# First weight slices in parts, a low part moved in group 24, first batch's up products ahead of the last down products

**Trace summary.** The page is one execution under the profiler, slowest core; times in us unless marked ns, Lnnn a source line. Parts: engine busy times, 40 slices in busy tenths (PEclk is TensorE's granted clock), DMA queues, the critical chain, the costliest instruction groups (busy, mean ns, idle before and its releaser), DMA issues.

```text
span 1072.0 us, 13168 instructions
## 1 busy us (share of the span) xinstructions
PE 1063.9 (99%) x4753; PEld 881.3 (82%) x4753; DVE 598.1 (56%) x838; ACT 452.6 (42%) x868; POOL 542.0 (51%) x555
## 2 busy tenths in 40 slices
PE   9999999999999999999999999999999999999997
PEld 8888888888888888888888888888878888888886
DVE  4735344395565565566774445555885445545568
ACT  4624336353343333333454333343644433342664
POOL 0501154542243232332798667666997667753406
PEclk9999999999999999999999999999999999999999
DMA  7401010101223213112132221223934221123834
GB/s 276 139 1 40 1 40 20 40 0 45 74 73 123 100 73 108 36 34 65 60 109 84 84 84 66 83 84 140 354 121 167 84 79 55 64 69 147 294 79 157
DMA packets 62063, 100.50 MB, mean 94 GB/s; under 512 B 5680, under 2 KB 35376, under 8 KB 61488
## 3 DMA queue, kind: packets, MB, share of 16 engines
q1 hardware_dynamic: 61424, 98.62, 26.8%
q10 hardware_dynamic: 576, 1.05, 0.3%
HBM read 77.63 MB, written 22.02 MB: 93 GB/s over the span
## 4 chain that ended last, share of the span: by engine, by line
PE 92%; DVE 4%; POOL 3%; issue 1%; ACT 1%; DVEq 0%; ACTq 0%; POOLq 0%
PE bank L736 30%; PE bank L738 30%; PE bank L737 30%; DVE z L1522 1%; DVE stats L1516 1%; PE bank L793 1%; DVE c_T_f L1321 1%; POOL c_B_lo L568 1%; POOL left_c L568 0%; POOL left_x L568 0%; PE bank L762 0%; POOL c_T_lo L568 0%; DVE H_lo L1369 0%; DVE mean_var L1518 0%; POOL W_lo L568 0%
## 5 line engine op out<-in xcount | busy, mean ns | idle before, releaser
L1398 DVE TENSOR_TENSOR acc<-bank,acc 128x512 f32<-128x512 f32 x224 | 151.4, 687 | 88.9 <-PE bank L738 88.2
L736 PE MATMUL bank<-H_hi,W_hi 128*128 128x512 f32 x512 | 199.3, 389 | 0.7 <-POOL W_lo L568 0.7
L737 PE MATMUL bank<-H_lo,W_hi 128*128 128x512 f32 x512 | 199.2, 389 | 0.0
L738 PE MATMUL bank<-H_hi,W_lo 128*128 128x512 f32 x512 | 199.2, 389 | 0.0
L568 POOL TENSOR_TENSOR left_x<-rawX,left_x 128x256 fp32r<-128x256 f32 x144 | 126.8, 881 | 99.7 <-ACT left_x L992 99.7
L992 ACT ACTIVATE left_x<-rawX 128x256 fp32r<-128x256 f32 x144 | 58.0, 410 | 167.9 <-DMA rawX<-mW_dram 86.2
L1381 DVE TENSOR_TENSOR u_t<-bank,s_t 128x512 f32<-128x512 f32 x64 | 44.2, 690 | 131.8 <-PE bank L738 125.1
L736 PEld LDWEIGHTS bank<-H_hi,W_hi 128*128 128x128 f32 x512 | 96.1, 188 | 21.0 <-POOL W_lo L568 1.2
L738 PEld LDWEIGHTS bank<-H_hi,W_lo 128*128 128x128 f32 x512 | 96.1, 188 | 20.1
L737 PEld LDWEIGHTS bank<-H_lo,W_hi 128*128 128x128 f32 x512 | 96.1, 188 | 19.9
L736 PE MATMUL bank<-x_T_hi,left_x 128*128 128x512 f32 x256 | 99.6, 389 | 0.0
(11 more groups left out here) (195 smaller groups left out, 2309.0 us busy)
## 6 DMA issues: line engine op xcount, KB each, us to landing
rawX<-mW_dram SPq DMA_DIRECT2D x16, 512.0 KB, 3.9
rawC<-mW_dram SPq DMA_DIRECT2D x16, 512.0 KB, 5.0
W_raw<-mW_dram SPq DMA_DIRECT2D x16, 512.0 KB, 3.7
xT_raw<-xT_dram SPq DMA_DIRECT2D x4, 1024.0 KB, 8.3
x_raw<-x_dram SPq DMA_DIRECT2D x4, 1024.0 KB, 6.1
rawX<-cW_dram SPq DMA_DIRECT2D x8, 512.0 KB, 3.8
W_raw<-cW_dram SPq DMA_DIRECT2D x8, 512.0 KB, 3.7
out_dram<-z SPq DMA_DIRECT2D x16, 256.0 KB, 2.0
```

What stands on the lines that cost most here:

```text
L736: pe.matmul(tile, sh, mh, start=first_one and n == 0, stop=False, skip_group_check=joined_group)
L737: pe.matmul(tile, sh, ml, start=False, stop=False, skip_group_check=joined_group)
L738: last = pe.matmul(tile, sl, mh, start=False, stop=last_one and n == len(terms) - 1, skip_group_check=joined_group)
L1398: op = dve.tensor_tensor(dst, src, dst, ALU.add)
```

**Old kernel.**

| what | us |
|---|---|
| median of 3 runs | 1073.81 (1073.79 to 1074.4) |
| the profiled execution's own time | 1073.88 |
| its span | 1072.0 |
| busy: TensorE / VectorE / GpSimd / ScalarE | 1063.9 / 598.1 / 542.0 / 452.6 |
| granted TensorE clock, share of full speed | 0.999 |
| TensorE's wait for W_lo, in the second half of the groups (once) | 0.7 |
| 17 warm-up transposes, start and length | 1.46, 3.89 |
| first WqT slice's high part (ScalarE), start and length | 4.39, 0.63 |
| first product of the head, start | 5.17 |
| Sqrt table load on ScalarE (tail), start and length | 1040.72, 1.28 |
| one row scaling / square root / reciprocal in the tail | 0.72 / 0.29 / 0.16 |
| statistics of batch 1's first tile, start | 1047.51 |

**Reference program.**

```python
# layer 0: attention with folded weights, then two MLPs and a clip
q, k, v = x @ Wq, x @ Wk, x @ Wv
attn = softmax(einsum('btd,bTd->btT', q, k) * 512 ** -0.5)
attn_out = einsum('btT,bTd->btd', attn, v) @ Wp + bp
cms = gelu(attn_out @ cW1 + cb1) @ cW2 + cb2 + one_hot(codes)[:, None]
mod = gelu(concat([attn_out, cms]) @ mW1 + mb1) @ mW2 + mb2
y = clip(x + cms + mod, 0, 1)
# layer 1: one of three adapters per batch, then a layer norm
h = gelu(y @ W_down[stream] + b_down[stream])      # 512 -> 256
h = y + h @ W_up[stream] + b_up[stream]            # 256 -> 512
out = layernorm(h, eps=1e-5) * ln_w[stream] + ln_b[stream]
```

**Modification.** The first slices of WqT and WkT are loaded in parts over two queues (WkT's two halves, WqT's first 128 columns and the rest), and the later slices' issues are divided otherwise; 14 warm-up transposes stand in place of 17. In group 24 GpSimd makes W_lo after `sum_2` and ahead of left part 1. In the tail, `adapter_up(0)` comes ahead of `adapter_down(3)`; the up tiles of batches 0 to 2 have their transposes first, by fours, and then their four products; batch 2 uses the other four banks; VectorE centres batch 0 between the low parts of the last two GELUs and takes its reciprocals after them. ScalarE's order in the tail is as it was.

```diff
+        def tile_of(b, t):
+            return bank[4 * (b != 2) + t]
...
-        WARM = 17
+        WARM = 14
...
-            for k in range(KT):
+            sp.dma_start(WkT_raw[:, 0, V // 2:], WkT[0:P, V // 2:]).then_inc(WkT_loaded[0], 16)
+            sp.dma_start(WqT_raw[:, 0, 0:P], WqT[0:P, 0:P]).then_inc(WqT_loaded[0], 16)
+            sp.dma_start(WqT_raw[:, 1, :], WqT[P:2 * P, :]).then_inc(WqT_loaded[1], 16)
+            for k in range(2, KT):
+                sp.dma_start(WkT_raw[:, k, :], WkT[k * P:(k + 1) * P, :]).then_inc(WkT_loaded[k], 16)
                 sp.dma_start(WqT_raw[:, k, :], WqT[k * P:(k + 1) * P, :]).then_inc(WqT_loaded[k], 16)
...
                     for s, t in sets:
                         sum_2(s, t)
+                    if g == 24:
+                        second_lo(second_set(g))
                     for s, t in sets:
                         left_lo(s, t, 1)
...
-                if MOD0 < g < GROUPS - 1:
+                if MOD0 < g < GROUPS - 1 and g != 24:
                     second_lo(second_set(g))
...
-            pe.wait_ge(WqkT_hi_made, 1)
+            pe.wait_ge(WqT0_hi_made, 1)
             for m in range(KT):
+                if m == 1:
+                    pe.wait_ge(WqkT_hi_made, 1)
...
-                for t in range(TT):
-                    if b == 0:
-                        pe.wait_ge(summed, outputs(GROUPS - 1, 1, t))
-                    else:
-                        pe.wait_ge(centred, TT * (b - 1) + t + 1)
-                    tile = bank[4 + t]
-                    for k in range(KT):
-                        pe.matmul(tile[:, cols(k)], y[:, k, cols(t)], ident[:, :], start=k == 0, stop=False, is_transpose=True)
-                    if t == 0:
+                step = TT if b < B - 1 else 1
+                for t0 in range(0, TT, step):
+                    for t in range(t0, t0 + step):
+                        if b == 0:
+                            pe.wait_ge(summed, outputs(GROUPS - 1, 1, t))
+                        elif b == 2:
+                            pe.wait_ge(adapter_gelu_made, 2 * BT * B)
+                        elif b == 1:
+                            pe.wait_ge(centred, t + 1)
+                        elif b == 3:
+                            pe.wait_ge(centred, TT + t + 1)
+                        for k in range(KT):
+                            pe.matmul(tile_of(b, t)[:, cols(k)], y[:, k, cols(t)], ident[:, :], start=k == 0, stop=False, is_transpose=True)
+                    if t0 == 0:
                         pe.wait_ge(adapter_gelu_lo_made, BT * (b + 1))
-                    product(tile[:, :], [((gh[:, k, cols(t)], gl[:, k, cols(t)]), (uh[:, k, :], ul[:, k, :]))
-                                         for k in range(BT)], first_one=False).then_inc(up_filled, 1)
+                    for t in range(t0, t0 + step):
+                        product(tile_of(b, t)[:, :], [((gh[:, k, cols(t)], gl[:, k, cols(t)]), (uh[:, k, :], ul[:, k, :]))
+                                                      for k in range(BT)], first_one=False).then_inc(up_filled, 1)
...
             adapter_down(2)
+            adapter_up(0)
             adapter_down(3)
-            adapter_up(0)
             adapter_up(1)
...
-            for k in range(KT):
-                act.dma_start(WkT_raw[:, k, :], WkT[k * P:(k + 1) * P, :]).then_inc(WkT_loaded[k], 16)
+            act.dma_start(WkT_raw[:, 0, 0:V // 2], WkT[0:P, 0:V // 2]).then_inc(WkT_loaded[0], 16)
+            act.dma_start(WqT_raw[:, 0, P:], WqT[0:P, P:]).then_inc(WqT0_rest_loaded, 16)
+            act.dma_start(WkT_raw[:, 1, :], WkT[P:2 * P, :]).then_inc(WkT_loaded[1], 16)
...
-            for k in range(KT):
+            act.wait_ge(WqT_loaded[0], 16)
+            act.activation(WqT_hi[:, 0, 0:P], WqT_raw[:, 0, 0:P], ACT.Copy).then_inc(WqT0_hi_made, 1)
+            act.wait_ge(WqT0_rest_loaded, 16)
+            act.activation(WqT_hi[:, 0, P:], WqT_raw[:, 0, P:], ACT.Copy).then_inc(WqkT_hi_made, 1)
+            for k in range(1, KT):
...
             gelu_lo_adapter(2)
+            for t in range(TT):
+                centre(0, t)
             gelu_lo_adapter(3)
-            layer_norm(0)
+            for t in range(TT):
+                scale_of(0, t)
             layer_norm(1)
```

More of the change, by code:

```diff
@@ L151, in layers_kernel @@
         WqT_loaded = [sem(f"WqT_loaded{k}") for k in range(KT)]
+        WqT0_rest_loaded = sem("WqT0_rest_loaded")
         WkT_loaded = [sem(f"WkT_loaded{k}") for k in range(KT)]
@@ L233, in layers_kernel @@
         WkT0_hi_made = sem("WkT0_hi_made")
+        WqT0_hi_made = sem("WqT0_hi_made")
         WqkT_lo_made = sem("WqkT_lo_made")
@@ L960, in xT_split_hi @@
                 act.activation(xT_hi[:, k, :], xT_raw[:, b, k, :], ACT.Copy).then_inc(xT_hi_made, 1)
-            for k in range(KT):
+            act.wait_ge(WqT_loaded[0], 16)
[3 more added lines that the diff above has]
+            for k in range(1, KT):
                 act.wait_ge(WqT_loaded[k], 16)
                 act.activation(WqT_hi[:, k, :], WqT_raw[:, k, :], ACT.Copy).then_inc(WqkT_hi_made, 1)
-                if k == 0:
-                    continue
                 act.wait_ge(WkT_loaded[k], 16)
@@ L1243, in attn_f @@
                     dve.tensor_scalar(ops[op][2][:, k, :], bank_of(n)[:, :], column, None, ALU.add).then_inc(lo_made, 1)
-            dve.wait_ge(WkT_loaded[0], 16)
+            dve.wait_ge(WkT_loaded[0], 32)
             dve.tensor_copy(WkT_hi[:, 0, :], WkT_raw[:, 0, :]).then_inc(WkT0_hi_made, 1)
+            dve.wait_ge(WqT0_hi_made, 1)
             for k in range(KT):
@@ L1510, in gelu_lo_adapter, with centre @@
                        .then_inc(adapter_gelu_lo_made, 1)
+            def centre(b, t):
+                n = TT * b + t
+                dve.wait_ge(up_filled, n + 1)
+                dve.bn_stats(stats[:, t, :], tile_of(b, t)[:, :]).then_inc(stats_made, 1)
+                dve.wait_ge(stats_made, n + 1)
+                dve.bn_aggr(mean_var[:, t, :], stats[:, t, :]).then_inc(var_made, 1)
+                if t == 0:
+                    dve.wait_ge(rows_loaded[b], 32)
+                dve.wait_ge(var_made, n + 1)
+                dve.scalar_tensor_tensor(z[b][:, t, :], tile_of(b, t)[:, :], mean_var[:, t, 0:1], ln_rows[b][:, 0, :],
+                                         ALU.subtract, ALU.mult).then_inc(centred, 1)
@@ new lines, in scale_of @@
+            def scale_of(b, t):
+                n = TT * b + t
+                dve.wait_ge(std_made, n + 1)
+                dve.reciprocal(rstd[:, t:t + 1], std[:, t:t + 1]).then_inc(rstd_made, 1)
+                if n >= POOL_ROWS:
+                    dve.wait_ge(rstd_made, n + 1)
+                    dve.wait_ge(centred, n + 1)
+                    dve.scalar_tensor_tensor(z[b][:, t, :], z[b][:, t, :], rstd[:, t:t + 1], ln_rows[b][:, 1, :],
+                                             ALU.mult, ALU.add).then_inc(last_done, 1)
@@ L1512, in layer_norm @@
             def layer_norm(b):
                 for t in range(TT):
[L1514 to L1530, removed]
+                    centre(b, t)
@@ L1532, in _ @@
+                    scale_of(b, t)
             gelu_low(GROUPS - 1, C21)
```

**Effect.** The kernel now needs 0.92% more time.

The changed kernel takes 1083.67 us (median of 5 runs, 1083.2 to 1085.12) against 1073.81 (5 runs, 1073.78 to 1074.4): +9.86 us, ratio 1.0092, 95% interval 1.0079 to 1.0104. The forecast of slower was right, the size was not: +5.9 us had been predicted.

What follows compares the result with a forecast made beforehand. The prediction took the tail to decide, VectorE setting the pace from about 1042 us and ScalarE's queue opening it. Tail +5.3, group 24 +1.0 and head -0.4 gave +5.9 us: 1079.7 us, range 1077.8 to 1081.2.

Steps and rivals of the forecast that it cites:

- The tail: Tail: batch 0's up tiles ahead delay the last GELU and ScalarE's queue 7.3 us; VectorE waits for the square root; +5.3 us.
- each further row scale: Tail, three scales after the first: each behind a scaling, square root and reciprocal, an estimated 1.2 us a tile.
- Group 24: Group 24: GpSimd waits for W_hi before left part 1, delaying the second product of group 25; +1.0 us.
- a wait of 1.7 us replaces one of 0.7: Second product of group 25 starts about 798.3, not 796.6, while TensorE's 0.7 us wait for W_lo ends; +1.0 us.
- The head: Head: smaller first loads let the first products start perhaps 0.4 us before 5.17, an estimate; -0.4 us.

**Why the prediction was right on the tail and wrong in its sum.**

The changed kernel lost 9.86 us (1073.81 to 1083.67). The main cause is the tail: with its part of the change alone the kernel took 1079.44 us against 1074.22, +5.22 us. The second is the low part moved in group 24: that line alone cost 3.61 us. The head cost about 0.7 us by the trace. The forecast of +5.9 us fell 3.96 us short: 2.61 in group 24, 1.09 in the head, none in the tail, and 0.26 that no part alone shows. The step that failed is that of group 24: one wait of 1.7 us in place of one of 0.7, with nothing behind it.

- **The tail: +5.3 us forecast, 5.28 in the trace, 5.22 alone.** The step was that the four up tiles of batch 0, put ahead of the last down products, delay the last GELU and everything behind it in ScalarE's queue by 7.3 us, so that VectorE does its four centrings early and then stands before the first square root. That held, at 7.24 us by the trace: the idle time ahead of the first reciprocal went from 1.68 to 3.36 us, and with the four bias additions (2.56 us) put ahead of the last GELU on ScalarE, and nothing else moved, the kernel fell from 1079.44 to 1077.11 us. Had the transposes by fours or VectorE's split order made the loss, that run would have stayed where it was. The 2.89 us that it still lost have the same source by its trace: the first square root is still late, the first reciprocal behind it by 4.86 us, and batch 1's first statistics by 3.27 us. For each further row scale 1.2 us had been estimated and 1.14 were measured.
- **Group 24: +1.0 us forecast, 3.61 measured alone.** The step was that GpSimd, with W_lo moved ahead, stands for ScalarE's W_hi while left part 1 is undone, and that TensorE waits for that left part. The mechanism at the next product was right: GpSimd stood 5.76 us for W_hi with left part 1 undone behind it, and TensorE stood 2.09 us where 1.7 had been forecast. That the left part was done at 798.43, for about 798.3 forecast, is partly luck: W_lo took 2.38 us, not up to 2.85, and the left part 1.17, not 0.7, and the forecast's own sizes add up to 798.45. The product that waits started at 796.39 in the kernel before, not at 796.6, which is its second pass. What failed is the step that let this be all: "a wait of 1.7 us replaces one of 0.7". GpSimd's other work was late too, and one piece of it had a taker: SyncE saves a piece that GpSimd splits, waited 12.3 us for it in place of 6.7, and behind it in its queue stood the store of batch 1's y, then the load of x into its place, on which VectorE's additions, a join, a GELU, W_hi and W_lo of the next group hang. TensorE waited 1.7 us for that W_lo. With the store alone put ahead of the piece in SyncE's queue, that wait was gone and the line's cost fell from 3.61 to 1.90 us, though GpSimd was as late as before; what is left then is the net cost of the first wait, which +1.0 was to cover. With W_lo behind left part 1, the gap at the product was gone, and the kernel still lost 2.71 us, by its trace to the chain through SyncE.
- **The lower clock behind the gap.** In the changed kernel TensorE's passes nearly kept their pace for 1.48 us behind the gap of 2.09 us, and then eight of them started 0.43 us apart in place of 0.23, at a granted clock of 0.66 from 800 to 805 us: 4.88 us for fourteen passes that take 3.18 at full clock. The prediction had no term for it. It cost about half a microsecond: at the pass behind the third batch's down product TensorE was 3.89 us late by this part of the change (4.58 less the head's 0.69), and with the line alone, the same gap and a full clock, 3.36 us late. It cost no more because the next W_lo was due when SyncE's chain let it come, and TensorE waited 0.7 us for it when slowed, 1.7 us when not. The Trainium skill's page "TensorE: Matmul & The Clock Gate", Part 1, knows two levels of this clock, and its section "Wait — 56ns, not 53.3ns?" has 426.7 ns for a pass of 512 columns at the lower one; the trace agrees with 0.43 us.
- **The head: -0.4 us forecast, +0.69 in the trace.** The step that smaller first loads bring the first product forward held, 4.36 for 5.17, twice the 0.4 us that had been estimated. The step that this reaches the end failed: TensorE then needs the second slice, which landed later. ScalarE began on it at 6.64 in place of 5.63, and TensorE waited 0.80 us for its low part; from there it was 0.69 us late (the same pass at 9.46 in place of 8.77). With the head's part alone the kernel took 1074.66 us against 1073.89 (ratio 1.0004, 0.9995 to 1.0013), too little to be told from nothing by the times. The DMA view of the first 16 us, GB/s in 40 slices, first before and then after, shows how the loads came in:

```profile
GB/s 0 0 0 0 15 200 256 358 405 394 379 369 394 394 384 410 410 410 405 364 364 399 410 379 410 384 353 333 410 404 343 404 405 384 399 394 410 394 389 384
```

```profile
GB/s 0 0 0 0 36 143 369 327 384 350 307 271 292 266 318 282 364 343 379 389 405 389 379 389 410 410 410 405 405 394 399 384 399 369 389 394 394 374 389 394
```

  From 4 to 6.4 us (slices 11 to 16) the queues moved 266 to 318 GB/s where they had moved 369 to 410. The first slices came in shorter rows, and two more issues stood ahead of the second ones; which of these made the second slice late, no run separates. The Trainium skill, "DMA: Bandwidth & Descriptors", section "Issuing engines are not separate DMA queues", has it that loads issued from two engines run on the same 16 DMA engines and interleave; the trace agrees in that the first slice of WkT, halved over two queues, was in use at 3.68 in place of 4.57, while the rate was no higher and the second slice came later.
- **The range, 1077.8 to 1081.2 us,** left 1.5 us above its sum, where 3.96 were missing: the sum had no term for what a late engine does to the queues behind it.

**What to carry to other kernels.**

When work is moved in one engine's queue, go through all takers of what is now behind it, other queues of transfers included, and not only the next product: here nearly half of a moved line's cost, 1.71 of 3.61 us, came from a store that stood behind a late piece in SyncE's queue. When an engine is given work ahead of a chain that another engine's queue ends with, ask what opens the next stage; four centrings done early were worth little, because the square root behind the last GELU came 7.2 us later. And an operand that arrives earlier gains nothing when the next one arrives later.

**What the runs showed of the hardware that was not expected.**

- The same idle gap of TensorE, 2.09 us at the same product (2.13 with the store moved too), was followed by a lower granted clock in the changed kernel (0.66 from 800 to 805 us) and by a full one in the two runs with the line but without the other parts. The mean granted clock of whole runs points the same way: 0.994 to 0.996 in all five of the changed kernel, 0.996 to 0.997 with the tail's part alone, 0.999 in all six with the line alone. Of the eight runs with the store moved too, the two lowest, at 0.997, were also the longest, 1076.75 and 1077.6 us against 1075.32 to 1076.23; whether the clock fell behind the gap in these two, no trace shows. So one profile does not tell what a gap of this length costs.
- While GpSimd made W_lo (2.39 us), one VectorE subtraction of 512 columns took 2.78 us in place of 0.67, as VectorE's timeline of the kernel after shows; the three other runs with W_lo moved show 2.78 or 2.79.

```profile
795.82 2.78 DVE L1393 TENSOR_TENSOR H_lo<-u_t,H_hi 128x512 fp32r<-128x512 f32 x1
...
799.12 0.67 DVE L1393 TENSOR_TENSOR H_lo<-s_t,H_hi 128x512 fp32r<-128x512 f32 x1
```

- A releaser in the waits can be a neighbour that ended at the same moment: the gap was put down to a join that ended 0.02 us from the left part that TensorE waited for.
